# Raw projection rows, roots on VectorE and a re-ordered sorted stage in a Mamba block with a mixture of experts

## Chip, cores and metric

The kernel runs on one core of one Trainium2 chip. The metric is device time in microseconds of one execution. The runs shown of the kernel before took 400.78, 400.90 and 401.97 us, with a median of 400.9.

## The reference

One layer is computed for 32 sequences of 256 tokens with 128 features, 8192 tokens in all, in float32.

The first half is a state-space block. A projection gives two halves of 256 features. The first goes through a causal convolution of four taps and a SiLU, and then through a linear recurrence with 16 states per feature, summed with C. It is multiplied by the SiLU of the second half and projected back to 128 features. The input is added, and a layer norm without scale follows (epsilon 1e-5).

The second half is a mixture of experts on that normalised row x:

```
mu = mean(x); var = mean((x - mu)^2)
h = (x - mu) / sqrt(var + 1e-5) * gamma + beta
shared = silu(h @ sw1.T) @ sw2.T              # ternary weights, 256 hidden features
probs = softmax(h @ router_w.T)               # 8 experts
routed = probs[top] * (silu(h @ ew1[top].T) @ ew2[top].T)
out = layernorm(x + shared + routed)
```

Each row passes its own best expert only. Since x is already normalised, the second norm needs only the variance of the first: with v the variance of the projected row, x has the factor k = (v + eps)^-1/2, h the factor ((1 + eps) v + eps^2)^-1/2, and the two differ by a ratio close to one.

## The kernel before, in words

Five engines run their own instruction lists and meet at semaphores; the order of each list is written out by hand. TensorE is PE in the profile, VectorE DVE, ScalarE ACT, GpSimd POOL, and SyncE (SP) issues loads. The kernel has four stages: convolution, recurrence, projection and sorted experts.

**Projection stage.** It handles 16 blocks k of 512 tokens, four tiles of 128 rows each. For each block TensorE multiplies the gate input (`x2`, L476) two blocks ahead, and projects (`project`, L494 and L496) into two PSUM banks, one pair for even and one for odd blocks; each tile takes 128 columns of the row and 8 router columns. The pair comes free again when the rows (`c_z`) and router columns (`c_lg`) of the block two before have left. ScalarE computes the gates (`gates`, L687), adds the bias to the input (`add_out_bias`, L693) and keeps prepared expert weights (`keep_w`, L722). VectorE multiplies rows and gates (`gate_mul`, L975), takes mean and variance of each tile from PSUM (L1137, L1141), and gathers rows for the block three ahead (`gather`, L967).

Then comes the chain of a block. VectorE writes the variance with its epsilon (`var_a`, L1146). GpSimd raises it to the power -1/2 (`root`, L1355, into `kk`). VectorE scales the router columns with it (`shift_and_logits`, L1155). ScalarE scales the rows into `z_rows` (`normalise`, L705), which frees the bank.

**Routing.** The blocks form three batches, blocks 0 to 4, 5 to 9 and 10 to 15. Routing a batch is a chain of 29 steps on VectorE, each with one to three small operations and a wait on the step before (`r`, semaphore `r_dve`): steps 0 to 5 find the best expert (`first_choice`, L1008 to L1022), steps 6 to 22 the slot of every row (`place_rows`, L1032 to L1081), steps 23 to 28 the queue of pages (`queue_pages`, L1087 to L1109). In between TensorE counts rows (`count`, L504 to L507, after step 5) and spreads the queue (`spread_queue`, L511, after step 27), and ScalarE takes exponentials (L710). In batches 0 and 1 the steps stand between the block's own work (`beside`). The last batch has steps 0 to 5 before the sorted stage and the others within it (`in_between`). GpSimd also raises a ratio to 1/2 per batch (`widths`, L1360), a column of the row that goes along.

**Sorting.** GpSimd scatters each tile of rows to its slots in a page table in memory by one indirect DMA (`sort_rows`, L1376), 64 in all. They stand in its list between the roots: four of batch 0 after each root of blocks 7 to 11, three of batch 1 after each of blocks 12 to 14, the rest after the last root. A row has 131 words: 128 features, its number, its probability and the width.

**Sorted stage.** There are 71 pages of 128 rows that share an expert. Pages 0 to 12 need batch 0, pages from 13 batch 1 and pages from 33 batch 2 (`FIRST`). SyncE loads the pages in order (L345) into a ring of 48; page j waits for the turn of page j - 8's group and, where a batch begins, for all its scatters. TensorE transposes a group of four pages (`turn`, L527; group j/4 + 1 in loop j), and in loop j runs `up(j)` (L554, L557) and `down(j - 2)` (L568, L571), each 0.9 us or so. ScalarE takes the hidden layer's SiLU (`hidden`, L759), scales and shifts the turned group (`keep_h`, L731), and finishes rows (`finish`, L767). VectorE copies the page's expert weights (`fetch`, L1180, four pages ahead), adds the shared and the routed part (L1209, L1215), and takes the statistics of the last norm (L1223 to L1254). GpSimd scatters finished pages to the output (L1393). The output of `down` alternates between two banks, 5 and 7, in the first ten pages, and then takes three.

Of the kernel before, what the change touches and what calls it, by code (L numbers as in the profile page):

```python
# [32 lines left out]
ROW = DM + 3  # L33
# [32 lines left out]
def build(nc, xT, in_wT, in_w_nat, in_b, conv_w, conv_b, a_log, b_par, c_par, log_dt, out_wT, out_w_nat, out_b,  # L66
# [4 lines left out]
    with ExitStack() as ctx:  # L71
# [68 lines left out]
        var_a = [sb(f"var_a{r}", [P, TB]) for r in range(2)]  # L140
        kk = sb("kk", [P, NT])
# [3 lines left out]
        half_neg = sb("half_neg", [P, TB])  # L145
        half_pos = sb("half_pos", [P, MAXT])
# [69 lines left out]
        def part(at, width):  # L216
            return scratch[:, 1024 + at:1024 + at + width]

        mx, best, posf, total, ratio = (part(24 * m, 24) for m in range(5))
# [31 lines left out]
            "r_dve", "r_exp", "r_pe", "r_cst", "r_sinv", "fill_in", "unused", *(f"scat{b}" for b in range(NB)),  # L251
            "w_in1", "w_in2", "w_q", "w_sub", "w_s", "w_t", "w_c",
            *(f"d_in{r}" for r in range(ZS)), "d_t", "d_h", "d_w", "d_up", "d_act", "d_o", "d_f1", "d_f", "d_st", "d_ag", "d_rt", "d_nb", "d_y",
# [98 lines left out]
        def _(pe):  # L352
# [130 lines left out]
            def project(k):  # L483
# [92 lines left out]
            pe.wait_ge(S["c_z"], NT - TB)  # L576
# [18 lines left out]
        def _(act):  # L595
# [141 lines left out]
            for k in range(NBLK):  # L737
# [6 lines left out]
                if k >= 1:  # L744
                    normalise(k - 1)
# [7 lines left out]
            normalise(NBLK - 1)  # L753
# [28 lines left out]
        @block.vector  # L782
        def _(dve):
# [214 lines left out]

            def first_choice(b, s):
# [3 lines left out]
                if s == 0:  # L1003
                    dve.wait_ge(S["c_lg"], R_BLK[b + 1])
                    dve.wait_ge(S["r_cst"], 12)
                    if b:
                        dve.wait_ge(S["r_sinv"], b)
                    r(v.tensor_tensor(lg, lg, over_t(l_bias[:, :], n), ALU.add))  # L1008
                    r(v.tensor_scalar(ratio[:, 0:n], mv[:, t0:t1, 1], EPS, None, ALU.add))
                elif s == 1:  # L1010
                    r(v.tensor_reduce(mx[:, 0:n], by_t(lg), AX.X, ALU.max))
                    r(v.reciprocal(ratio[:, 0:n], ratio[:, 0:n]))
                elif s == 2:
                    r(v.tensor_tensor(hot, lg, over_e(mx[:, 0:n], n), ALU.is_equal))
                    r(v.tensor_scalar(ratio[:, 0:n], ratio[:, 0:n], -EPS, 1.0 + EPS, ALU.mult, ALU.add))
# [105 lines left out]
            def beside(k, m):  # L1121
# [12 lines left out]
            def moments(k):  # L1134
                dve.wait_ge(S["c_out"], k + 1)
# [328 lines left out]
```

## Time and profile before

| | |
|---|---|
| time of the profiled execution | 401.37 us |
| its span, first to last instruction | 399.4 us |
| mean granted TensorE clock | 0.964 |
| PE busy | 355.6 us (89%) |
| DVE busy | 302.6 us (76%) |
| ACT busy | 236.2 us (59%) |
| POOL busy | 196.2 us (49%) |
| chain that ended last | PE 73%, POOL 11%, DVE 9%, issue 4% |

The busy shares are means over four stages with different limits, so the table alone does not name a bound. The chain that ended last is followed back from the last instruction; POOL is on it in the projection stage and in the tail. A matmul's end is modelled, so consecutive rows of PE overlap. In the timeline, a bracket behind a row gives the idle time of the engine before it and what ended that.

### The profile page before, as it was taken

What the parts mean: (1) busy time and instruction counts of PE and PEld (TensorE: products, weight loads), DVE (VectorE), ACT (ScalarE), POOL (GpSimd) and SP (SyncE); (2) the same over time, 40 slices, a digit from 0 to 9 for tenths busy, and PEclk for the clock granted to TensorE, in tenths of its full rate; (3) what the DMA queues carried; (4) which work ended last, traced back from release to release, by engine and by line L of the source; (5) the groups of instructions that cost most, each with busy time, mean ns of one, the idle gap of its engine ahead of it and who ended that gap; (6) DMA issues with size and microseconds to landing.
All of it is one profiled execution on the core that took longest, in us unless ns stands there. A gap on an engine that the chain in (4) does not pass through costs nothing.

```text
span 399.4 us, 8348 instructions
## 1 busy us (share of the span) xinstructions
PE 355.6 (89%) x2684; PEld 265.3 (66%) x2684; DVE 302.6 (76%) x1050; ACT 236.2 (59%) x465; POOL 196.2 (49%) x216
## 2 busy tenths in 40 slices
PE   9999999999999899998785839899999999999900
PEld 3444444344444577785655739899999999999900
DVE  7989986577777898988677564977877877888840
ACT  5998484555554679796554453335665566567520
POOL 2432333421100022337887887677777745447771
PEclk9999999999999999999998997999999999999955
DMA  5226690395500021111221421233233222211110
GB/s 158 78 28 137 130 145 10 113 267 200 213 2 2 29 80 53 54 55 53 92 57 40 108 62 55 67 95 91 76 102 87 82 71 79 68 55 48 53 49 17
DMA packets 46970, 32.58 MB, mean 82 GB/s; under 512 B 26720, under 2 KB 39776, under 8 KB 46928
## 3 DMA queue, kind: packets, MB, share of 16 engines
q1 hardware_dynamic: 41168, 18.01, 19.6%
q0 software_dynamic: 5184, 13.78, 9.7%
q8 instruction: 21, 0.34, 0.4%
q10 hardware_dynamic: 576, 0.27, 0.3%
q14 instruction: 21, 0.17, 0.1%
HBM read 16.16 MB, written 13.77 MB: 75 GB/s over the span
## 4 chain that ended last, share of the span: by engine, by line
PE 73%; POOL 11%; DVE 9%; issue 4%; ACT 1%; POOLq 0%; DVEq 0%; ACTq 0%
PE bank L392 12%; PE bank L557 8%; PE bank L568 7%; PE bank L571 7%; PE bank L554 7%; POOL sorted_rows L1376 7%; PE bank L415 5%; PE bank L433 5%; PE bank L398 4%; PE bank L476 4%; PE bank L444 4%; PE bank L496 3%; POOL kk L1355 2%; PE bank L494 2%; PE bank L527 2%
## 5 line engine op out<-in xcount | busy, mean ns | idle before, releaser
L1393 POOL DMA_INDIRECT out<-u_reg,e_reg x71 | 69.3, 976 | 36.3 <-ACT u_reg L767 23.5
L759 ACT ACTIVATE u_reg<-bank 128x512 f32<-128x512 f32 x71 | 42.5, 598 | 61.3 <-PE bank L557 60.8
L1376 POOL DMA_INDIRECT sorted_rows<-t_reg,slot x64 | 66.2, 1035 | 20.3 <-issue 17.8
L392 PE MATMUL bank<-work,late 128*128 128x512 f32 (+3 forms) x112 | 50.2, 590 | 0.0
L1355 POOL TENSOR_TENSOR kk<-var_a,half_neg 128x4 f32<-128x4 f32 x16 | 16.5, 1031 | 64.0 <-DVE var_a L1146 63.8
L1320 POOL TENSOR_TENSOR work<-work 128x512 f32<-128x512 f32 x18 | 23.0, 1276 | 49.1 <-DVE work L847 49.0
L557 PE MATMUL bank<-u_reg 128*128 128x128 f32 x284 | 44.9, 281 | 1.8 <-DVE u_reg L1180 1.8
L554 PE MATMUL bank<-u_reg 128*128 128x128 f32 x284 | 44.1, 279 | 2.0 <-ACT t_reg L705 2.0
L568 PE MATMUL bank<-u_reg 128*128 128x128 f32 x284 | 43.8, 277 | 0.0
L571 PE MATMUL bank<-u_reg 128*128 128x128 f32 x284 | 43.8, 277 | 0.0
L1209 DVE SCALAR_TENSOR_TENSOR u_reg<-e_reg,bank 128x128 f32<-128x128 f32 x71 | 24.6, 347 | 25.0 <-PE bank L571 23.6
L496 PE MATMUL bank<-w_ext,work 128*128 128x136 f32 x256 | 41.1, 284 | 0.0
L554 PEld LDWEIGHTS bank<-u_reg 128*128 128x128 f32 x284 | 38.4, 196 | 2.2 <-issue 2.2
L557 PEld LDWEIGHTS bank<-u_reg 128*128 128x128 f32 x284 | 37.8, 194 | 2.6 <-DVE u_reg L1180 2.4
L392 PEld LDWEIGHTS bank<-work,late 128*128 128x128 f32 x112 | 21.2, 190 | 27.0 <-issue 26.0
L568 PEld LDWEIGHTS bank<-u_reg 128*128 128x128 f32 x284 | 37.8, 194 | 0.2 <-issue 0.2
L571 PEld LDWEIGHTS bank<-u_reg 128*128 128x128 f32 x284 | 37.9, 194 | 0.0
L1180 DVE COPY u_reg<-u_reg 128x512 f32 x71 | 31.3, 444 | 7.8 <-issue 6.6
L494 PE MATMUL bank<-x_ext,e_reg 128*128 128x136 f32 x128 | 26.8, 292 | 10.2 <-DVE work L975 5.1
L767 ACT ACTIVATE u_reg<-u_reg,late 128x128 f32<-128x128 f32 x71 | 33.0, 485 | 4.8 <-DVE late L1254 4.8
L496 PEld LDWEIGHTS bank<-w_ext,work 128*128 128x128 f32 x256 | 35.5, 195 | 0.0
L705 ACT ACTIVATE t_reg<-bank,kk 128x128 f32<-128x128 f32 x64 | 18.3, 371 | 26.8 <-DVE logits L1155 26.8
(211 smaller groups left out, 727.0 us busy)
## 6 DMA issues: line engine op xcount, KB each, us to landing
work<-xT SPq DMA_DIRECT2D x32, 256.0 KB, 2.8
sorted_rows<-o_reg POOLq DMA_DIRECT2D x6, 786.0 KB, 4.0
e_reg<-sorted_rows SPq DMA_DIRECT2D x71, 65.5 KB
out<-u_reg,e_reg POOLq DMA_INDIRECT x71, 2.2
t_reg<-t_reg SPq DMA_DIRECT2D x8, 128.0 KB, 3.2
work<-ew SPq DMA_DIRECT2D x8, 128.0 KB, 4.0
t_reg<-ew SPq DMA_DIRECT2D x1, 1024.0 KB, 11.1
sorted_rows<-t_reg,slot POOLq DMA_INDIRECT x64, 2.4
```

Of the source, the lines that this page charges most:

```text
L392: mm(tap_columns(at, tap), w_taps[:, tap * P:(tap + 1) * P], seen_columns(xT_sb[k % XR], tap), start=(tap == 3), stop=False)
L494: mm(out_tile(k, j), xb[k % 3][:, cols], x_ext[:, :], start=True, stop=False)
L496: last = mm(out_tile(k, j), yT[k % 3][h][:, cols], w_ext[:, h, :], start=False, stop=(h == NH - 1))
L554: mm(bank[2 + j % 3][:, h * P:(h + 1) * P], w1T[:, h * P:(h + 1) * P], moving, start=True, stop=True)
L557: last = mm(bank[2 + j % 3][:, FF + h * P:FF + (h + 1) * P], ws[j % WS][:, 0, h * P:(h + 1) * P], moving, start=True, stop=True)
L568: mm(bank[D_BANK[j]][:, 0:DM], hs[j % 4][:, h * P:(h + 1) * P], w2T[:, h * P:(h + 1) * P], start=(h == 0), stop=(h == FH - 1))
L571: last = mm(bank[D_BANK[j]][:, DM:2 * DM], hs[j % 4][:, FF + h * P:FF + (h + 1) * P], ws[j % WS][:, 1, h * P:(h + 1) * P], start=(h == 0), ...
L759: af(hs[j % 4], bank[2 + j % 3][:, :], ACT.Silu).then_inc(S["d_act"], 1)
L767: af(yt[j % YR], fb[j % FR], ACT.Identity, bias=norm[n % NRING][:, 4, m:m + 1], scale=norm[n % NRING][:, 2, m:m + 1]).then_inc(S["d_y"], 1)
L1180: v.tensor_copy(ws[j % WS], routed[:, :, bass.ds(at, FF)]).then_inc(S["d_w"], 1)
L1376: g.indirect_dma_start(sorted_rows, bass.IndirectOffsetOnAxis(ap=slot[:, t:t + 1], axis=0), z_rows[:, t, :], None).then_inc(S[f"scat{b}"], 16)
L1393: g.indirect_dma_start(out, bass.IndirectOffsetOnAxis(ap=zs[j % ZN][:, DM:DM + 1].bitcast(I32), axis=0), yt[j % YR], None).then_inc(S[f"d_ ...
```

## The change

The projected rows leave PSUM unscaled. ScalarE copies the four tiles of a block into `z_rows` and the router columns into `logits` (`leave_bank`), as soon as the block is projected. VectorE takes the statistics from `z_rows`, one block later. It computes both roots of a whole batch by an integer first guess and three Newton rounds (`root_inputs`, `root_step`), and scales the batch's logits (`scale_logits`). Both roots travel with the row, which gets 132 words. For block 15 alone GpSimd computes the roots (`last_root`), between the 14th and 15th scatter of batch 1. A page is scaled by its rows' root when it has been loaded (`scale_page`, ScalarE, six pages ahead), before its turn. In the sorted stage the turn moves from loops 0, 4, ... to 2, 6, ..., `fetch` moves ahead of the routed addition, `down(0)` stands before the wait for block 15, and the last batch's routing starts in page 1 and is spread over pages 1 to 9.

```diff
-ROW = DM + 3
+ROW = DM + 4
@@ TensorE
-                    pe.wait_ge(S["c_z"], TB * (k - 1))
+                    pe.wait_ge(S["c_z"], k - 1)
...
-                    pe.wait_ge(S[f"d_in{j % ZS}"], 16 * (j // ZS + 1))
+                    pe.wait_ge(S["d_z"], j + 1)
...
             for j in range(NPOS + 2):
                 if j == 2:
-                    pe.wait_ge(S["c_z"], NT)
+                    down(0)
+                    pe.wait_ge(S["c_z"], NBLK)
                     pe.wait_ge(S["c_lg"], NBLK)
                 if j < NPOS:
                     up(j)
-                if j % LOAD == 0 and j // LOAD + 1 < NG:
+                if j % LOAD == 2 and j // LOAD + 1 < NG:
                     turn(j // LOAD + 1)
-                if j == 1:
+                if j >= 3:
+                    down(j - 2)
+                if j == 6:
                     count(NB - 1)
-                if j >= 2:
-                    down(j - 2)
-                if j == 8:
+                if j == 12:
                     spread_queue(NB - 1)
@@ ScalarE
-            def normalise(k):
-                act.wait_ge(S["c_lg"], k + 1)
+            def leave_bank(k):
+                act.wait_ge(S["c_out"], k + 1)
...
-                for j in range(TB):
-                    t = TB * k + j
-                    af(z_rows[:, t, 0:DM], out_tile(k, j), ACT.Copy, scale=kk[:, t:t + 1]).then_inc(S["c_z"], 1)
+                af(z_rows[:, cols, 0:DM].rearrange("p (n j) w -> p n j w", n=2), raw[:, :, :, 0:DM], ACT.Copy)\
+                    .then_inc(S["c_z"], 1)
+                af(logits[:, :, cols].rearrange("p e (n j) -> p n j e", n=2), raw[:, :, :, DM:XW], ACT.Copy)\
+                    .then_inc(S["c_lg"], 1)
+            def scale_page(j):
+                act.wait_ge(S[f"d_in{j % ZS}"], 16 * (j // ZS + 1))
+                af(zs[j % ZN][:, 0:DM], zs[j % ZN][:, 0:DM], ACT.Copy, scale=zs[j % ZN][:, DM + 3:DM + 4]).then_inc(S["d_z"], 1)
...
-                    normalise(k - 1)
+                    leave_bank(k - 1)
+                if k == NBLK - 2:
+                    for j in range(LOAD):
+                        scale_page(j)
...
-            normalise(NBLK - 1)
...
                     hidden(j)
-                    if j % LOAD == 0 and j // LOAD + 1 < NG:
+                    if j == 0:
+                        leave_bank(NBLK - 1)
+                        for m in range(LOAD, LOAD + 2):
+                            scale_page(m)
+                    if j % LOAD == 2 and j // LOAD + 1 < NG:
                         keep_h(j // LOAD + 1)
-                if j == 1:
+                if j == 4:
                     exponentials(NB - 1)
                 for t in range(NPOS):
                     if F_AT[t] == j:
                         finish(t)
+                if j + LOAD + 2 < NPOS:
+                    scale_page(j + LOAD + 2)
@@ VectorE
+            def root_inputs(b, from_block, to_block):
+                x = root_views(b, from_block, to_block)[0]
+                tiles = slice(TB * from_block, TB * to_block)
+                dve.wait_ge(S["r_dve"], n_r[0])
+                dve.wait_ge(S["c_ag"], tiles.stop)
+                r(v.tensor_scalar(x[:, 0, :], mv[:, tiles, 1], 1.0 + EPS, EPS * EPS, ALU.mult, ALU.add))
+                r(v.tensor_scalar(x[:, 1, :], mv[:, tiles, 1], EPS, None, ALU.add))
+            def root_step(b, s, to_block):
+                x, h, y, t = root_views(b, R_BLK[b], to_block)
+                dve.wait_ge(S["r_dve"], n_r[0])
+                if s == 1:
+                    r(v.tensor_scalar(h.bitcast(I32), x.bitcast(I32), 1, None, ALU.arith_shift_right))
+                elif s == 2:
+                    r(v.tensor_scalar(y.bitcast(I32), h.bitcast(I32), -1.0, float(0x5f3759df), ALU.mult, ALU.add))
+                elif s % 3 == 0:
+                    r(v.tensor_tensor(h, x, y, ALU.mult))
...
+            def scale_logits(b):
...
+                dve.wait_ge(S["c_lg"], R_BLK[b + 1])
+                if b == NB - 1:
+                    dve.wait_ge(S["c_k"], 1)
+                r(v.tensor_tensor(logits[:, :, t0:t1], logits[:, :, t0:t1], over_e(y[:, 0, :], n), ALU.mult))
+                r(v.tensor_tensor(t[:, 0, :], x[:, 0, :], y[:, 0, :], ALU.mult))
+                r(v.tensor_copy(z_rows[:, t0:t1, DM + 3], y[:, 0, :]))
...
-                    if 0 <= g <= 5:
-                        route(b, g)
-                    elif 17 <= g <= 38:
-                        route(b, g - 11)
-                    elif g == 45:
+                    if 9 <= g <= 13:
+                        for s in range(3 * (g - 9), min(3 * (g - 8), ROOT_STAGES + 1)):
+                            batch_root(b, s)
+                    elif 14 <= g <= 16:
+                        route(b, 2 * (g - 14))
+                        route(b, 2 * (g - 14) + 1)
+                    elif 21 <= g <= 36:
+                        for s in range(6 + 3 * (g - 21) // 2, min(6 + 3 * (g - 20) // 2, 28)):
+                            route(b, s)
+                    elif g == 52:
                         route(b, 28)
...
+                if k:
+                    moments(k - 1, k)
...
+            dve.wait_ge(S["w_c"], 9)
+            for j in range(WS):
+                fetch(j)
+            root_inputs(NB - 1, R_BLK[NB - 1], NBLK - 1)
+            for s in range(1, ROOT_STAGES):
+                root_step(NB - 1, s, NBLK - 1)
+            moments(NBLK - 1, NBLK)
+            root_inputs(NB - 1, NBLK - 1, NBLK)
...
-            for stage in range(6):
-                route(NB - 1, stage)
             def in_between(j, m):
+                slot_at = 4 * j + m
+                if slot_at == 4:
+                    scale_logits(NB - 1)
+                elif 5 <= slot_at <= 10:
+                    route(NB - 1, slot_at - 5)
+                elif 16 <= slot_at <= 37:
+                    route(NB - 1, slot_at - 10)
+                elif j == 13 and m == 2:
                     route(NB - 1, 28)
...
                 if j < NPOS:
                     add_shared(j)
+                if j + WS < NPOS:
+                    fetch(j + WS)
+                if j < NPOS:
+                    add_routed(j)
...
-                if j + WS < NPOS:
-                    fetch(j + WS)
@@ GpSimd
-            for k in range(NBLK):
-                root(k)
...
+            def last_root():
...
+                g.tensor_tensor(y, x, half_neg.rearrange("p (m t) -> p m t", m=2), ALU.pow).then_inc(S["c_k"], 1)
...
+            row_numbers()
+            sort_rows(0, 0, 20)
+            sort_rows(1, 0, 14)
+            last_root()
...
-            sort_rows(1, 9, 20)
-            widths(2)
+            sort_rows(1, 14, 20)
             sort_rows(2, 0, 24)
@@ tables
-D_BANK = [(5, 7)[j % 2] if j < 10 else 5 + j % 3 for j in range(NPOS)]
+D_BANK = [(7, 5)[j % 2] if j < 16 else 5 + j % 3 for j in range(NPOS)]
```

## Rows read from the trace of the kernel before

**Rows 1.** Stretches: us, busy by engine (instructions), TensorE clock, DMA share, GB/s.
```profile
161.00:229.30 68.30, 56.95 (x357) 45.69 (x355) 52.02 (x230) 43.29 (x94) 47.07 (x40) 0.98 0.23 66
229.30:240.80 11.50, 4.71 (x29) 4.40 (x28) 6.51 (x25) 6.69 (x14) 9.21 (x10) 0.88 0.24 65
...
265.60:378.90 113.30, 113.29 (x1009) 112.92 (x1007) 89.63 (x429) 68.89 (x137) 75.35 (x77) 1.00 0.26 75
```
**Rows 2.** Waits, 161 to 230 us: total us, times, longest.
```profile
DVE logits L1155 <- POOL kk L1355: 14.9, 6, 4.1
```
**Rows 3.** Timeline of GpSimd: start us, us, engine, line, operation.
```profile
187.27 1.04 POOL L1355 TENSOR_TENSOR kk<-var_a,half_neg 128x4 f32<-128x4 f32 x1
188.51 2.06 POOL L1376 DMA_INDIRECT sorted_rows<-t_reg,slot  x1 [0.20 <-issue]
...
248.87 4.40 POOL L1360 TENSOR_TENSOR t_reg<-o_reg,half_pos 128x24 f32<-128x24 f32 x1
255.44 1.03 POOL L1376 DMA_INDIRECT sorted_rows<-t_reg,slot  x1 [2.16 <-DVE o_reg L1087]
...
284.86 0.95 POOL L1376 DMA_INDIRECT sorted_rows<-t_reg,slot  x1 [0.30 <-issue]
```
**Rows 4.** Timeline of TensorE, projection stage and start of the sorted stage.
```profile
137.51 0.40 PE L494 MATMUL bank<-x_ext,e_reg 128*128 128x136 f32 x2
...
142.01 0.40 PE L494 MATMUL bank<-x_ext,e_reg 128*128 128x136 f32 x2
...
228.83 0.63 PE L496 MATMUL bank<-w_ext,work 128*128 128x136 f32 x4
...
238.70 1.01 PE L504 MATMUL bank<-o_reg,late 128*128 128x192 f32 x2 [4.77 <-DVE o_reg L1022]
...
257.50 0.60 PE L527 MATMUL bank<-ident,e_reg 128*128 128x128 f32 x4
257.93 0.61 PE L568 MATMUL bank<-u_reg 128*128 128x128 f32 x4
```
**Rows 5.** Groups of ScalarE in the projection stage: count, busy us, mean ns, idle.
```profile
L717 ACT ACTIVATE e_reg<-e_reg,scales 128x128 f32<-128x128 f32 x18 | 5.6, 401 | 0.0
L722 ACT ACTIVATE u_reg<-bank 128x512 f32<-128x512 f32 x9 | 5.5, 607 | 0.0
```
**Rows 6.** Timeline of VectorE, blocks 9 to 13.
```profile
188.45 1.22 DVE L975 TENSOR_TENSOR work<-work 128x1024 f32<-128x1024 f32 x1
...
190.39 0.36 DVE L1141 BATCH_NORM_AGGREGATE mv<-stats 128x2 f32<-128x6 f32 x4
...
190.99 1.30 DVE L967 STREAM_TRANSPOSE work<-u_reg 128x512 f32<-128x512 f32 x2
...
195.58 1.22 DVE L975 TENSOR_TENSOR work<-work 128x1024 f32<-128x1024 f32 x1
...
200.26 1.29 DVE L967 STREAM_TRANSPOSE work<-u_reg 128x512 f32<-128x512 f32 x2
...
202.78 1.22 DVE L975 TENSOR_TENSOR work<-work 128x1024 f32<-128x1024 f32 x1
...
208.07 0.13 DVE L1052 TENSOR_TENSOR o_reg<-o_reg 128x16 f32<-128x16 f32 x1
...
212.36 0.15 DVE L1055 TENSOR_TENSOR o_reg<-o_reg 128x8 f32<-128x8 f32 x1
...
219.64 0.17 DVE L1155 TENSOR_TENSOR logits<-bank,kk 128x32 f32<-128x32 f32 x1
```
**Rows 7.** Timeline of VectorE in the tail, two dependent steps.
```profile
383.14 0.16 DVE L1248 SCALAR_TENSOR_TENSOR late<-late 128x3 f32<-128x3 f32 x1
383.34 0.16 DVE L1250 SCALAR_TENSOR_TENSOR late<-late 128x3 f32<-128x3 f32 x1
```
**Rows 8.** DMA issues of the page: KB each, us to landing.
```profile
u_reg<-in_w_nat SPq DMA_DIRECT2D x1, 64.0 KB, 2.7
...
sorted_rows<-t_reg,slot POOLq DMA_INDIRECT x64, 2.4
```

More of the change, by code:

```diff
@@ L217, in part @@
             return scratch[:, 1024 + at:1024 + at + width]
-        mx, best, posf, total, ratio = (part(24 * m, 24) for m in range(5))
+        mx, best, posf, total = (part(24 * m, 24) for m in range(4))
+        rt_x, rt_h, rt_y, rt_t = (part(768 + 48 * m, 48) for m in range(4))
         v2 = part(128, 16).bitcast(I32)
@@ new lines, in root_step @@
+            def root_step(b, s, to_block):
[7 more added lines that the diff above has]
+                    r(v.tensor_tensor(h, x, y, ALU.mult))
+                elif s % 3 == 1:
+                    r(v.scalar_tensor_tensor(out=t, in0=h, scalar=-0.5, in1=y, op0=ALU.mult, op1=ALU.mult))
+                else:
+                    r(v.scalar_tensor_tensor(out=y, in0=t, scalar=1.5, in1=y, op0=ALU.add, op1=ALU.mult))
@@ L999, in first_choice, with batch_root @@
+            def batch_root(b, s):
+                if s == 0:
+                    root_inputs(b, R_BLK[b], R_BLK[b + 1])
+                elif s < ROOT_STAGES:
+                    root_step(b, s, R_BLK[b + 1])
+                else:
+                    scale_logits(b)
             def first_choice(b, s):
@@ L1190, in _ @@
                 beside(k, 0)
-                if k == NBLK - 1:
-                    dve.wait_ge(S["w_c"], 9)
-                    for j in range(WS):
-                        fetch(j)
-                moments(k)
-                if k + 3 < NBLK:
-                    gather(k + 3, 0)
-                beside(k, 10)
-                if k + 3 < NBLK:
-                    gather(k + 3, 1)
-                beside(k, 11)
-                shift_and_logits(k)
+                if k:
+                    moments(k - 1, k)
+                else:
+                    for m in range(1, 10):
+                        beside(0, m)
+                for h in range(NH):
+                    if k + 3 < NBLK:
+                        gather(k + 3, h)
+                    beside(k, 10 + h)
+                beside(k, 12)
+                beside(k, 13)
+            dve.wait_ge(S["w_c"], 9)
[6 more added lines that the diff above has]
+            root_inputs(NB - 1, NBLK - 1, NBLK)
             def add_shared(j):
@@ L1255, in row_root @@
                                            op1=ALU.mult).then_inc(S["d_nb"], 1)
-            for stage in range(6):
-                route(NB - 1, stage)
             def in_between(j, m):
-                stage = 6 + 4 * j + m
-                if stage <= 27:
-                    route(NB - 1, stage)
-                elif j == 9 and m == 2:
+                slot_at = 4 * j + m
[6 more added lines that the diff above has]
+                elif j == 13 and m == 2:
                     route(NB - 1, 28)
@@ L1351, in _ @@
             pool.wait_ge(S["fill_in"], 16 * (PAGES // FILL))
-            def root(k):
-                pool.wait_ge(S["c_u"], k + 1)
-                g.tensor_tensor(kk[:, TB * k:TB * (k + 1)], var_a[k % 2][:, :], half_neg[:, :], ALU.pow).then_inc(S["c_k"], 1)
-            def widths(b):
-                pool.wait_ge(S["r_dve"], r_at(b, 2))
-                n = TB * ROUTE[b]
-                g.tensor_tensor(z_rows[:, R_TILE[b]:R_TILE[b + 1], DM + 2], ratio[:, 0:n], half_pos[:, 0:n],
-                                ALU.pow).then_inc(S["r_sinv"], 1)
+            def last_root():
+                n, cols = R_TILE[NB] - R_TILE[NB - 1], slice(TB * (NBLK - 1) - R_TILE[NB - 1], TB * NBLK - R_TILE[NB - 1])
+                x, y = (ap[:, 0:2 * n].rearrange("p (m t) -> p m t", m=2)[:, :, cols] for ap in (rt_x, rt_y))
+                pool.wait_ge(S["r_dve"], r_at(NB - 1, 0) - R_STEPS[0] - SCALE_OPS)
+                g.tensor_tensor(y, x, half_neg.rearrange("p (m t) -> p m t", m=2), ALU.pow).then_inc(S["c_k"], 1)
             def row_numbers():
@@ L1408 @@
 EDGES = 8
-R_STEPS = (2, 2, 2, 2, 1, 1, 1, 2, 3, 1, 1, 1, 1, 1, 1, 2, 2, 2, 2, 2, 2, 3, 3, 1, 2, 3, 1, 2, 2)
+ROOT_STAGES = 12
+SCALE_OPS = 3
+ROOT_OPS = 2 + ROOT_STAGES - 1 + SCALE_OPS
+R_STEPS = (2, 1, 1, 2, 1, 1, 1, 2, 3, 1, 1, 1, 1, 1, 1, 2, 2, 2, 2, 2, 2, 3, 3, 1, 2, 3, 1, 2, 2)
 def r_at(b, s):
     more = (s >= 25) + (s >= 26) if b == NB - 1 else 0
-    return 2 + b * sum(R_STEPS) + sum(R_STEPS[:s + 1]) + more
-D_BANK = [(5, 7)[j % 2] if j < 10 else 5 + j % 3 for j in range(NPOS)]
+    more += 2 if b == NB - 1 else 0
+    return 2 + b * (sum(R_STEPS) + ROOT_OPS) + ROOT_OPS + sum(R_STEPS[:s + 1]) + more
+D_BANK = [(7, 5)[j % 2] if j < 16 else 5 + j % 3 for j in range(NPOS)]
 D_PREV = [max((i for i in range(j) if D_BANK[i] == D_BANK[j]), default=-1) for j in range(NPOS)]
```

79 lines of the change are left out of this document (24 added, 55 removed).

## The prediction

> **What bounds the kernel now.** I read the busy table in stretches first. TensorE is full from 265.6 to 378.9 us, but in the routing stretch of the projection stage (blocks 5 to 15, 161.0 to 229.3) it is busy 56.95 of 68.3 us, and around the start of the sorted stage 4.71 of 11.5, at a clock of 0.88 [rows 1]. Next the waits: in the routing stretch VectorE's scaled router columns (L1155) wait 14.9 us for GpSimd's roots (L1355) [rows 2]. Then GpSimd's timeline: each root stands in one in-order queue behind four scatters of sorted rows, 23 of which in a row take 29.4 us, 1.28 each (255.44 to 284.86) [rows 3]. So each block goes round GpSimd's root, VectorE's logits, ScalarE's normalised rows and the release of the bank to TensorE: 11 blocks in 68.3 us, 6.2 each, where an early block takes 4.50 (137.51 to 142.01) [rows 4]. In the sorted stage TensorE is the bound; GpSimd has to deliver pages 13 to 32 (batch 1) and 33 to 70 (batch 2) in time.
>
> **The change part by part.** The sum is made on the profiled execution: span 399.4 us, time 401.37, so 1.97 lies around the span; the median of the runs is 400.9, 0.47 less. E is the end of block 15's projection, now 229.3 (228.83 and four matmuls) [rows 4].
>
> *Raw rows leave the bank.* Two ScalarE copies replace four scaled ones. The 128x512 copy is bounded by the 0.607 us of the same shape (L722) [rows 5]; the 128x32 copy by the 128x128 one below it, 0.40, and nothing. Both wait for the projection alone, so the bank no longer hangs on GpSimd. TensorE's own floor for blocks 5 to 15 is 56.95 less 1.4 (a mean clock of 0.98 over 68.3 us, [rows 1]) less some 2 for overlapping ends: 53.2 is what I take. The first five blocks (23.5 us, against 5 x 4.50) win 0.8 of their 1.0.
>
> *Roots move to VectorE.* A quiet block now costs it 188.45 to 192.29, 3.84 us [rows 6]; without the variance step (0.13) it is 3.7. Per batch come two inputs, eleven dependent steps and three scalings. Dependent small operations start 0.20 apart (383.14, 383.34) [rows 7]; independent ones, as the four aggregates at 190.39, 0.09 to 0.10 apart [rows 6]. So a root costs 13 x 0.20 + 0.6 = 3.2, with ends of 1.6 and 4.5 if the wider tiles take 0.1 or 0.3 each. First choice: 195.58 to 200.26 less the quiet 2.54 is 2.14 [rows 6]; three small operations leave (0.35), one comes, and steps in pairs expose some 0.2: 2.1. Placing: 202.78 to 208.12 less 3.84 is 1.5, and 212.36 to 219.64 less 3.84 is 3.44 [rows 6]; 1.5 steps per slot expose 0.6: 5.5. The three iterations after a batch's last block thus cost 3 x 3.7 + 3.2 + 2.1 + 5.5 = 21.9. Gated rows are each iteration's first act (1.2). They come for block 9 at 1.3 + 21.9 + 1.2 = 24.4 after block 5's start; TensorE alone would be there after 4 x 4.94 + 1.4 = 21.2: 4.94 is 4.50 and four transposes, 0.44 (like 257.50 to 257.93); the 1.4 is a count and a queue spread, four matmul pairs of some 0.3 to 0.4 (a pair of 192 columns took 1.01 at half clock) [rows 4]. The count, queued before block 7 on TensorE, takes about 2.1 of that wait and the gated rows the rest. I take 3.0 per batch, 6.0 for two; ends 0 and 12. E becomes 161.0 - 0.8 + 53.2 + 6.0 = 219.4: **9.9 us earlier**.
>
> The Trainium skill (VectorE: DVE Perf Modes, "The DRAIN you can't avoid") says a semaphore between chained VectorE operations costs nothing extra. Rows 7 against rows 6, 0.20 against 0.10, speak otherwise here; by the rule a root would be some 1.6 us and the sum 381.7, the first rival's lesser form, which keeps a part of its chance from this.
>
> *GpSimd's new order: 20 rows of batch 0, 14 of batch 1, the last root, 6, 24, then the outputs.* Batch 0's slots come at about 180, its rows end by 206 to 209 and are loaded before block 15 (216). Batch 1's slots come in block 12's iteration, 10 us before E; its 14 rows (17.9, plus about 1 of collisions) end at E + 9. The last root, 128x8, lies between 1.04 (128x4) and 4.40 (128x24) [rows 3]: 1.7 by the nearer end, so E + 10.7 to 11.3. On VectorE the scaling of batch 2's logits waits for it at page 1, natural at E + 7.6; behind it stand page 2's addition and the weight copy for page 6, which TensorE wants at E + 10.4 and gets at E + 14: **a wait of 3.6**. The last six rows end at E + 18.9; their landing is 2.4, the load of 13 is 2.7 by a 64 KB load [rows 8]: page 13 at E + 24. On ScalarE its scaling stands between hidden 7 (E + 18.8 with that wait) and hidden 8, which up 10 needs at E + 22.6: hidden 8 ends at 24.9, **a wait of 2.3**, and 1 more until page 15 is scaled, half of which is covered.
>
> *Sorted stage.* From 265.6 to 378.9 TensorE does 59 ups, 61 downs and 14 turns of 0.44: 0.893 per up or down [rows 1]. Up to the third turn (now loop 10) that is 19 x 0.893 + 2 x 0.44 + a count of 1.0 = 18.9; with waits of 3.6, 2.3 and 0.5 and hidden 0's start 0.6, E + 25.9. Now the turn for pages 12 to 15 stands in loop 8 at 257.50, E + 28.2, after a stall of 4.77 for the last routing and at half clock [rows 4]. After it, 121.4 us less two loops (3.8) remain: 117.6. Batch 2's slots come at page 8, E + 28; 24 rows take 30.7, landing and load 5.1: page 33 at E + 63.8, hidden 29 and page 35's scaling after it, and the turn of loop 30 at E + 65 instead of 63.9: 1.3. Thereafter ScalarE, busy 68.89 of 113.3 us for some 60 pages [rows 1], 1.15 a page, takes on the new scaling, 0.40 by the 128x128 one [rows 5]: 1.55 of 1.9, hidden; in the last loops that finish two rows the cover is gone, up to 0.4 in each of four. Copying weights earlier is nothing while VectorE has its 23.7 idle us of 113.3 [rows 1]. TensorE ends at E + 25.9 + 117.6 + 1.3 = E + 144.8 against E + 149.6: **4.8 us**. The tail is as now, 399.4 - 378.9 = 20.5: outputs start by E + 60, 71 x 1.28 end them at E + 151 at the earliest, before the tail's end.
>
> Sum: 399.4 - 9.9 - 4.8 = 384.7; plus 1.97 is 386.7, less 0.47: **386.2 us**.
>
> **Rivals.**
> 1. *Chains cost less.* If dependent steps start 0.10 apart, the loss per batch falls from 3.0 to under 1 and E to 215: 381.7. If the last root also ends before page 1's scaling wants it, the 3.6 and 2.3 go: 375.8. For: the aggregates' spacing. Against: rows 7, and GpSimd's 14 rows cannot start before batch 0's 20 end.
> 2. *GpSimd's rows run late.* A scatter that met the gating product (L975, 188.45) took 2.06 instead of 0.96 (188.51) [rows 3, 6]. Each of some seven meetings can cost 1.1; I took 2. With 5 more, pages 13 and 33 and the last root slip by as much, and TensorE's longer waits bring the clock of now, 0.88 in the stretch with the 4.77 wait, at 1.2 instead of 2.4 GHz for part of it: a pair of 128x192 matmuls takes 1.01 us after it, and some 4 us are lost [rows 1, 4]. 386.2 + 5 + 4 is 395.
> 3. *Slower: GpSimd's queue becomes the bound of the sorted stage.* If rows beside VectorE's two-operand work took 2.06 + 0.30 throughout, batch 2's 24 rows would take 26 us more, page 33 and every page behind it: 412. It decides from about 1.9 a row (24 x 0.6 eats the 14.7). Against it: 24 rows at 1.28 beside just that work [rows 3]. The Trainium skill (SBUF — State Buffer, "Who interferes with whom") infers that a tensor_tensor does not hold up descriptor generation; the 2.06 at 188.51 lies on the gating product and differs, so this keeps a small chance.
> 4. *Nothing.* If something else (the gates' ring, ScalarE's table loads after a batch) sets the routing blocks at 6.2, the sorted gain and the added waits cancel: about 400.9.
>
> **How the numbers follow.** Forecast 0.53 (its own range 381 to 391), rival 1 0.22, rival 2 0.15, rival 3 0.06, rival 4 0.04. The range 376 to 396 takes in the first two rivals and leaves out some 0.17. Faster by over 0.3% (1.2 us, about what a measurement tells from no change) is 0.53 + 0.22 + 0.13 = 0.88, since 0.02 of rival 2 is put past the old time; within 0.3% 0.04; slower 0.08.
>
> **What would show it.** Right: no GpSimd releaser in the blocks' waits; projections about 4.9 apart except after blocks 6 and 8, 11 and 13; E near 219; GpSimd's last root near E + 11, with VectorE's logits waiting for it; ScalarE waiting for a page load near pages 13 and 33. Wrong: E over 224 (VectorE or ScalarE heavier than summed), scatters over 1.5 us apart, TensorE waiting in every fourth page later on, or a tail longer than 20.5.

## The result and the profile after

The changed kernel takes 394.81 us (median of 4 runs, 393.67 to 395.74) against 401.44 for the kernel before on the same chip (4 runs): ratio 0.983 [0.981, 0.985], 6.6 us. The forecast was 386.2 from 400.9: the direction held and the time lies in the stated range, but the gain is 6.6 where 14.7 was forecast. The profiled execution has a span of 392.9 (time 394.75). As before, E is the end of block 15's projection, taken as the start of its last four matmuls plus 0.46.

| part | before | forecast | after |
|---|---|---|---|
| start of block 5 | 161.0 | 160.2 | 160.6 |
| E | 229.3 | 219.4 | 225.8 |
| E to TensorE's end | 149.6 | 144.8 | 146.2 |
| tail | 20.5 | 20.5 | 20.9 |

The span is 8.2 longer than the forecast's 384.7: 6.4 in E, 1.4 in the sorted stage, 0.4 in the tail.

First the busy table in three stretches of the changed kernel, which answers to [rows 1]: the routing blocks, the first 36 us of the sorted stage, and the rest.

```profile
core 0: us, PE busy (x) PEld busy (x) DVE busy (x) ACT busy (x) POOL busy (x), PEclk, DMA share, GB/s
160.63:225.81 65.18, 58.01 (x357) 47.22 (x356) 56.70 (x246) 40.90 (x80) 31.59 (x29) 0.95 0.25 72
225.81:261.90 36.09, 30.59 (x238) 29.46 (x237) 29.16 (x144) 18.20 (x38) 17.87 (x18) 0.91 0.21 59
261.90:371.50 109.60, 108.77 (x974) 108.37 (x973) 88.41 (x410) 82.04 (x186) 79.00 (x81) 1.00 0.28 79
```

From 261.9 TensorE is full but for 0.8, so nearly all that went otherwise is in the first two stretches. Next, rows picked out of TensorE's timeline, as in all timelines below (start, duration, shape, idle before with its releaser): starts of blocks 5, 8, 9 and 10, the count of each early batch, and block 14, the first turn (L525) and block 15.

```profile
160.63 0.40 PE L492 MATMUL bank<-x_ext,e_reg 128*128 128x136 f32 x2
173.42 0.54 PE L502 MATMUL bank<-o_reg,late 128*128 128x160 f32 x2 [3.20 <-DVE o_reg L1072]
175.47 1.11 PE L494 MATMUL bank<-w_ext,work 128*128 128x136 f32 x4
181.38 0.40 PE L492 MATMUL bank<-x_ext,e_reg 128*128 128x136 f32 x2
187.04 0.47 PE L492 MATMUL bank<-x_ext,e_reg 128*128 128x136 f32 x2
192.05 0.40 PE L492 MATMUL bank<-x_ext,e_reg 128*128 128x136 f32 x2
204.40 0.54 PE L502 MATMUL bank<-o_reg,late 128*128 128x160 f32 x2 [2.75 <-DVE o_reg L1072]
218.27 0.47 PE L492 MATMUL bank<-x_ext,e_reg 128*128 128x136 f32 x2 [0.38 <-DVE work L987]
222.16 0.91 PE L525 MATMUL bank<-ident,e_reg 128*128 128x128 f32 x3 [0.71 <-ACT e_reg L726]
222.96 0.47 PE L492 MATMUL bank<-x_ext,e_reg 128*128 128x136 f32 x2
225.35 0.63 PE L494 MATMUL bank<-w_ext,work 128*128 128x136 f32 x4
```

GpSimd's roots are gone from the blocks' waits, as forecast: nothing answers to the 14.9 us of [rows 2]. But block 9 starts 26.4 us after block 5 and block 14 26.2 after block 10, where 24.2 was forecast. What the eye catches is the count's waits (3.20 and 2.75) and the projection behind the first at 1.2 GHz: four matmuls at 175.47 take 1.11, the same four 0.63 at 225.35.

VectorE in the same blocks (gating products for blocks 6, 7 and 9, a batch's root between the first two, and the product for block 14):

```profile
162.13 1.23 DVE L987 TENSOR_TENSOR work<-work 128x1024 f32<-128x1024 f32 x1 [0.70 <-ACT work L686]
164.02 0.87 DVE L1192 BATCH_NORM_STATS2 stats<-t_reg 128x6 f32<-128x128 f32 x4 [0.66 <-ACT t_reg L702]
168.81 0.20 DVE L1032 SCALAR_TENSOR_TENSOR o_reg<-o_reg 128x40 f32<-128x40 f32 x1
169.04 0.33 DVE L1042 TENSOR_TENSOR logits<-logits,o_reg 128x160 f32<-128x160 f32 x1
169.45 1.22 DVE L987 TENSOR_TENSOR work<-work 128x1024 f32<-128x1024 f32 x1
174.61 0.48 DVE L1082 TENSOR_TENSOR_SCAN o_reg<-late,bank 128x160 f32<-128x160 f32 x1 [0.64 <-PE bank L505]
185.71 1.18 DVE L987 TENSOR_TENSOR work<-work 128x1024 f32<-128x1024 f32 x1
216.88 1.24 DVE L987 TENSOR_TENSOR work<-work 128x1024 f32<-128x1024 f32 x1
```

From 164.02 to 186.89 VectorE is idle for longer than 0.1 only once, for 0.64. That is the quieter, and as the runs show the true, reading of the same blocks.

In the sorted stage, TensorE's waits up to the fourth turn and behind it, then ScalarE at the first turn and around page 4:

```profile
237.53 0.71 PE L555 MATMUL bank<-u_reg 128*128 128x128 f32 x4 [1.03 <-DVE u_reg L1218]
239.01 0.33 PE L525 MATMUL bank<-ident,e_reg 128*128 128x128 f32 x1 [0.55 <-ACT e_reg L726]
241.20 0.47 PE L525 MATMUL bank<-ident,e_reg 128*128 128x128 f32 x1 [1.86 <-ACT e_reg L726]
241.47 1.06 PE L566 MATMUL bank<-u_reg 128*128 128x128 f32 x4
251.88 0.60 PE L525 MATMUL bank<-ident,e_reg 128*128 128x128 f32 x4
258.76 0.70 PE L509 MATMUL bank<-o_reg,late 128*128 128x256 f32 x2 [1.82 <-DVE o_reg L1154]
293.83 0.33 PE L525 MATMUL bank<-ident,e_reg 128*128 128x128 f32 x1 [0.83 <-ACT e_reg L726]
```

```profile
221.70 0.99 ACT L726 ACTIVATE e_reg<-e_reg 128x128 f32<-128x128 f32 x3 [0.70 <-DMA e_reg<-sorted_rows]
234.03 1.28 ACT L710 ACT_TABLE_LOAD   x1
238.30 0.36 ACT L710 ACTIVATE logits<-logits 128x192 f32<-128x192 f32 x1 [2.98 <-DVE o_reg L1068]
238.57 0.39 ACT L726 ACTIVATE e_reg<-e_reg 128x128 f32<-128x128 f32 x1
238.97 1.28 ACT L765 ACT_TABLE_LOAD   x1
240.76 0.39 ACT L726 ACTIVATE e_reg<-e_reg 128x128 f32<-128x128 f32 x1
```

ScalarE loads the exponential's table, waits 2.98 for batch 2's logits, and loads the old table again, 234.03 to 240.25. The scaling of page 10 stands behind the wait (238.57) and that of page 11 behind the second load (240.76), so the third turn stops for 0.55 + 1.86, and TensorE goes on at 1.2 GHz (1.06 for four matmuls at 241.47). The fourth turn, for pages 12 to 15, comes at E + 26.1, where E + 25.9 was forecast, but for another reason than the forecast gave.

GpSimd (the third of batch 0's rows, the first and the third of batch 1's, the last root):

```profile
185.91 1.83 POOL L1416 DMA_INDIRECT sorted_rows<-t_reg,slot  x1 [0.30 <-issue]
214.32 0.97 POOL L1416 DMA_INDIRECT sorted_rows<-t_reg,slot  x1 [2.75 <-DVE o_reg L1137]
216.87 0.97 POOL L1416 DMA_INDIRECT sorted_rows<-t_reg,slot  x1 [0.30 <-issue]
232.88 1.71 POOL L1402 TENSOR_TENSOR o_reg<-o_reg,half_neg 128x8 f32<-128x8 f32 x1
```

### The profile page after: what moved, and what is told of

Same layout as the page of the kernel before. It is cut to its first block and busy times, and to the rows that moved or that the text cites. A ratio compares the mean times of both kernels' runs of the same rounds, so it can differ in the third digit from the quotient of the medians.

```text
span 392.9 us, 8367 instructions
## 1 busy us (share of the span) xinstructions
PE 354.8 (90%) x2684; PEld 265.0 (67%) x2684; DVE 309.2 (79%) x1062; ACT 249.7 (64%) x504; POOL 171.3 (44%) x197
## 5 line engine op out<-in xcount | busy, mean ns | idle before, releaser
L1426 POOL DMA_INDIRECT out<-u_reg,e_reg x71 | 70.2, 989 | 28.1 <-ACT u_reg L773 14.4
L765 ACT ACTIVATE u_reg<-bank 128x512 f32<-128x512 f32 x71 | 42.3, 596 | 40.7 <-PE bank L555 40.3
L390 PEld LDWEIGHTS bank<-work,late 128*128 128x128 f32 x112 | 21.2, 190 | 27.0 <-issue 26.0
L686 ACT ACTIVATE work<-bank,small 128x512 f32<-128x512 f32 x32 | 20.2, 684 | 24.9 <-PE bank L474 24.1
L671 ACT ACTIVATE u_reg<-bank 128x512 f32<-128x512 f32 x32 | 17.4, 594 | 24.4 <-PE bank L442 24.4
L474 PE MATMUL bank<-work,w_in 128*128 128x512 f32 x64 | 30.3, 595 | 1.5 <-ACT work L686 1.5
```

The costliest lines, as they stand in the source:

```text
L390: mm(tap_columns(at, tap), w_taps[:, tap * P:(tap + 1) * P], seen_columns(xT_sb[k % XR], tap), start=(tap == 3), stop=False)
L474: last = mm(bank[h][:, :], w_in[:, DI + h * P:DI + (h + 1) * P], xT_sb[k % 2], start=True, stop=True)
L765: af(hs[j % 4], bank[2 + j % 3][:, :], ACT.Silu).then_inc(S["d_act"], 1)
L1426: g.indirect_dma_start(out, bass.IndirectOffsetOnAxis(ap=zs[j % ZN][:, DM:DM + 1].bitcast(I32), axis=0), yt[j % YR], None).then_inc(S[f"d_ ...
```

## The experiments

Runs e1 to e6 and e10 are single edits of the changed kernel, e7 to e9 join several; ratios are against the kernel before on the same chip. "5 to 9" and "10 to 14" are the times between the starts of those blocks, the sorted part is E to TensorE's end, each from the one profiled execution. In the four kernels with the same operations of VectorE in these rounds and the same count (changed, e2, e3, e10), "5 to 9" agrees to 0.1 us, and so does "10 to 14". By the ratio alone, e5 and e6 are not clear of the changed kernel: their intervals overlap with its own. The diffs are shortened; comments and dots stand for code left out.

| run | ratio [95%] | 5 to 9 | 10 to 14 | E | sorted part |
|---|---|---|---|---|---|
| changed kernel | 0.9831 [0.9808, 0.9853] | 26.4 | 26.2 | 225.8 | 146.2 |
| e1 count free | 0.9776 [0.9752, 0.9800] | 25.7 | 25.4 | 223.9 | 146.1 |
| e2 warm | 0.9832 [0.9807, 0.9857] | 26.4 | 26.2 | 224.7 | 146.5 |
| e3 early choice | 0.9823 [0.9790, 0.9855] | 26.4 | 26.1 | 225.3 | 144.7 |
| e4 late exponentials | 0.9746 [0.9711, 0.9781] | 27.1 | 27.0 | 228.0 | 142.7 |
| e5 late queue | 0.9792 [0.9764, 0.9821] | 25.1 | 25.1 | 224.0 | 147.1 |
| e6 short chain | 0.9786 [0.9759, 0.9813] | 26.6 | 25.5 | 224.8 | 146.0 |
| e7 joined | 0.9700 [0.9673, 0.9726] | 24.3 | 23.5 | 221.2 | 145.4 |
| e8 joined, earlier root | 0.9657 [0.9632, 0.9681] | 24.3 | 23.5 | 221.2 | 143.7 |
| e9 root on VectorE | 0.9616 [0.9593, 0.9639] | 24.3 | 23.6 | 221.5 | 141.3 |
| e10 no page scaling | 0.9749 [0.9723, 0.9774] | 26.4 | 26.2 | 224.4 | 142.0 |

**e1, the count waits for nothing.**

```diff
 def count(b):
-    pe.wait_ge(S["r_dve"], r_at(b, 5)); hot = route_rows(0, b)
+    hot = turn_hot   # batches 0 and 1: a constant choice made by GpSimd
```

> Changed kernel, but the counts of batches 0 and 1 (and the choice that their places use) take a constant choice, tile t to expert t mod 8, so TensorE's count waits for nothing; VectorE still works out the true choice in its old places (output differs in the routing of batches 0 and 1). Changed kernel: E (end of block 15's projection) 225.8, time 394.8. Theory A, the count's wait and the half clock behind it are the whole excess: 3.20 + 2.75 of waits and 1.4 + 1.2 of half clock come back, E 217 to 218.5, time 386 to 388. Theory B, VectorE's own work is next in line: block 8's gating product now ends at 179.65 and can move up only by the 0.64 that VectorE waited for the count, so block 8 starts near 179 instead of 181.4, 2.4 per batch: E 220.5 to 221.5, time 389.5 to 391 (up to 1 more if the first turn waits longer for its page loads). Theory C, the excess is elsewhere: E above 224.5, 394 to 395.5.

Measured 392.33. Theory A falls: both waits of the count are gone, and block 9 starts 0.7 sooner after block 5, where theory A needs some 4. No case met the numbers: E and the time lie between those of B and those of C. TensorE waits for the gating product of block 8 in its place, and block 9's product starts at 185.33, against 185.71:

```profile
179.43 0.47 PE L493 MATMUL bank<-x_ext,e_reg 128*128 128x136 f32 x2 [2.66 <-DVE work L994]
186.66 0.47 PE L493 MATMUL bank<-x_ext,e_reg 128*128 128x136 f32 x2
```

What came back, 0.7 and 0.9 a batch, is about the 0.64 and 0.74 that VectorE had waited for the counts. My figures for theory B were too hopeful: they followed block 8, and block 9's product is the one that decides.

**e2, TensorE kept busy through the count's wait.**

```diff
 def count(b):
+    for m in range(3): mm(bank[6], ident, w_in, start=True, stop=True)   # batches 0, 1
     pe.wait_ge(S["r_dve"], r_at(b, 5))
```

> Changed kernel with three 128x512 matmuls of no use put before the count of batches 0 and 1, about 0.86 us each, so that TensorE works through most of the wait of 3.20 and 2.75 and should not fall to 1.2 GHz. If the half clock after the wait costs TensorE time that nothing else hides: block 7 to 8 falls from 6.4 to about 5.0 to 5.5 (block 8's gating product, which ends at 179.65, is then the limit) and block 12 to 13 alike: E 223 to 224, time 392 to 393.2. If the half clock is hidden by VectorE's later products: E 225.3 to 226, time 394.2 to 395.5. If the extra matmuls delay the count: 395.5 to 397.

Measured 394.07. The wait at the count shrinks to 0.63 and the projection behind it runs at 2.4 GHz (0.63 for four matmuls), and block 9 stands where it was, now waiting for its gating product:

```profile
173.28 0.54 PE L507 MATMUL bank<-o_reg,late 128*128 128x160 f32 x2 [0.63 <-DVE o_reg L1077]
174.87 0.63 PE L494 MATMUL bank<-w_ext,work 128*128 128x136 f32 x4
186.92 0.47 PE L492 MATMUL bank<-x_ext,e_reg 128*128 128x136 f32 x2 [1.34 <-DVE work L992]
```

So the slower clock behind the count is hidden by VectorE's round: the ratio is the same, 0.9832 and 0.9831 with intervals of 0.0025 on either side.

**e3, root and choice in one piece before the gathers.**

```diff
-if 9 <= g <= 13: ...three root steps a slot
-elif 14 <= g <= 16: ...two choice steps a slot
+if g == 9: all root steps, the scaling, all six choice steps
```

> Changed kernel, but VectorE makes a batch's root, scaled logits and first choice in one piece right after the last block's aggregates, ahead of the two gathers and the next gating product. The choice then ends about 170.2 instead of 173.4, when TensorE gets to the count (170.2); the gating product behind it comes about 2.1 later, 172.6 instead of 170.6. Theory A or B: block 7 starts near 172.7 instead of 175.0 with no half clock, block 8 near 179 instead of 181.4 by VectorE's work: E 220.5 to 222, time 390 to 391.5. If the later gating product merely takes the place of the count's wait, clock included: E 224.5 to 226.5, time 394 to 396.

Measured 393.33: the count waits 1.15 and 0.63 instead of 3.20 and 2.75, blocks 7 and 8 come earlier, and block 9 starts at 187.04, to the hundredth as before the edit:

```profile
187.04 0.47 PE L492 MATMUL bank<-x_ext,e_reg 128*128 128x136 f32 x2 [1.34 <-DVE work L987]
```

VectorE no longer waits for the count, but its own steps between the products for blocks 6 and 9 (162.19 to 185.71) take 22.9 instead of 22.3: the root's now follow one another with nothing between them. That the two cancel to the hundredth is chance; what decides is again the length of VectorE's round and not the count's wait. E (225.3) fell into the last case, though for a reason that it did not name; the time missed its 394 by 0.7.

**e4, batch 2's exponentials at page 6.** `if j == 4` becomes `if j == 6` in ScalarE's sorted loop.

> Changed kernel, but ScalarE takes batch 2's exponentials at page 6 instead of page 4, where it waited 2.98 us for them and held up the scaling of page 11 and so the third turn's 2.4 us and some 2 us of half clock. If that stall is paid: the wait goes, the third turn starts about 2 earlier, E + 24: time 391.5 to 393.5. If page 13, whose load then bounds the fourth turn near E + 26, takes its place: 394 to 395.3, the wait moved from the turn at 239 to 241 to a later one. If the exponentials stall again two pages later: 394.5 to 396.

Measured 391.25, 0.25 below the first case; by the two ratios that is 3.4 less than the changed kernel, and the intervals do not meet. The profiled execution is the slowest of the four (393.4): its sorted part is 3.5 shorter, its E 2.2 later. The wait of 2.98 is gone, the fourth turn comes at E + 20.7 and stops there for 0.81 + 0.44 + 0.45, and now page 13's load is what ScalarE waits for, as the prediction had it:

```profile
242.74 0.36 ACT L710 ACTIVATE logits<-logits 128x192 f32<-128x192 f32 x1
249.28 0.40 ACT L726 ACTIVATE e_reg<-e_reg 128x128 f32<-128x128 f32 x1 [3.98 <-DMA e_reg<-sorted_rows]
```

**e5, less VectorE work before block 9's product.**

```diff
-elif 21 <= g <= 36: steps 6 to 27
-elif g == 52: step 28
+elif 21 <= g <= 36: steps 6 to 22
+elif 43 <= g <= 47: steps 23 to 27, one a slot
+elif g == 62: step 28
```

> Changed kernel, but the five queue steps of batches 0 and 1 (eight small VectorE operations, 1.2 to 1.4 us from 182.98 to 184.2 in batch 0) stand behind the gating product of block R+4 (9 and 14) instead of ahead of it; the queue's spread on TensorE and the two page lists follow one block later. Count, choice and slots stay. Theory B (VectorE works without a gap from 164.0 until block 9's gating product at 185.7, and alike for block 14): that product comes 1.2 to 1.4 earlier, blocks 9 and 14 with it: block 9 to block 5 25.1 instead of 26.4, E 223 to 224, time 391.5 to 393. Theory A (count's wait and clock): no change, E 225.5 to 226, 394 to 395.3.

Measured 393.35. This is the test that tells the theories apart, and VectorE's work decides: the count still waits 3.20, and block 9 comes 25.07 after block 5 (25.1 expected), block 14 25.13 after block 10.

```profile
160.44 0.40 PE L492 MATMUL bank<-x_ext,e_reg 128*128 128x136 f32 x2
173.24 0.54 PE L502 MATMUL bank<-o_reg,late 128*128 128x160 f32 x2 [3.20 <-DVE o_reg L1072]
185.51 0.47 PE L492 MATMUL bank<-x_ext,e_reg 128*128 128x136 f32 x2 [0.72 <-DVE work L987]
```

Of E's 1.8 the sorted part gave 0.9 back, so the time missed its 393 by 0.35. Page 6's weight copy, behind the last root, was now late by 2.55 instead of 1.03.

**e6, one Newton step fewer in batches 0 and 1.** `ROOT_STAGES` goes from 12 to 9; batch 2 keeps 12. The roots are then less exact.

> Changed kernel, with one Newton step (three dependent operations of 0.23 us) fewer in the roots of batches 0 and 1. Theory B: 0.7 less VectorE work before block 9's and block 14's gating products, so both come 0.7 earlier, E 224.3 to 224.8, time 393.2 to 394. If the root is hidden by the waits for the count or ScalarE: E 225.6 to 226.2, time 394.3 to 395.3.

Measured 393.12. Batch 1 gained 0.76, as expected. Batch 0 gained nothing in this execution: its count ran at 1.2 GHz (0.90, 0.74 and 0.74 for the three pairs, against 0.54, 0.43 and 0.43; the first is shown), and VectorE waited 1.52 for it instead of 0.64.

```profile
172.87 0.90 PE L502 MATMUL bank<-o_reg,late 128*128 128x160 f32 x2 [2.51 <-DVE o_reg L1072]
```

```profile
174.94 0.49 DVE L1082 TENSOR_TENSOR_SCAN o_reg<-late,bank 128x160 f32<-128x160 f32 x1 [1.52 <-PE bank L505]
```

That is how far the clock does reach VectorE. The same happened in e4's profile (VectorE's waits there 1.31 and 1.52), which accounts for 1.5 of the 2.2 by which its E is later.

**e7, e3 to e6 together** (one Newton step fewer in all batches).

> Changed kernel with four edits together: choice right behind the root, one Newton step fewer in every batch, queue steps behind block 9's and 14's gating products, and batch 2's exponentials at page 6. If VectorE's work is the bound, blocks 9 and 14 come 2.0 earlier each and the count waits little: E 221 to 222.5 (the first turn then waits up to 3 for its page loads, which keep their time: E 223 to 224); sorted part E + 141.5 to 143: time 386 to 389. If the first turn's loads take all of it back: E 225, time 389.5 to 391 (the exponentials alone gave 391.25).

Measured 389.40, E at 221.2. E is as expected, the time is 0.4 above the upper end, and the sorted part, 145.4, is 2.4 over its 143: with E earlier, GpSimd's last root is late against it, VectorE's scaling waits 3.89 for it, and page 6's weights are 3.68 late at E + 14.2. The prediction had put 3.6 at E + 14 here, for an E of 219.4.

```profile
235.48 0.79 PE L555 MATMUL bank<-u_reg 128*128 128x128 f32 x4 [3.68 <-DVE u_reg L1219]
```

**e8, e7 with the first weight copies before block 14's moments, and the last root after 12 rows of batch 1 instead of 14.**

> As the joined kernel, and VectorE copies the first four pages' weights before block 14's moments, where it waited 2.88 us, instead of behind them, and GpSimd makes the last root after 12 rows of batch 1 instead of 14. Block 15's moments then stand at about E + 2.5 instead of 4.3 and the last root ends about 2.5 earlier against E, so page 6's weight copy is never late. If the start of the sorted stage hangs on the last root: 0.6 to 1.5 less than the joined kernel. If page 13's load bounds the turn for pages 12 to 15 whatever the root does: within 0.5 of it.

Measured 387.55. The first wait falls to 1.50 and page 13's load shows in the fourth turn, 1.89 + 0.44 + 0.45. The sorted part is 1.7 shorter than e7's at the same E, a little more than the 0.6 to 1.5 expected.

**e9, e8 with block 15's root on VectorE.**

```diff
 root_inputs(NB - 1, NBLK - 1, NBLK)
+for s in range(1, ROOT_STAGES): root_step(NB - 1, s, NBLK, NBLK - 1)
-sort_rows(1, 0, 12); last_root(); sort_rows(1, 12, 20)
+sort_rows(1, 0, 20)
```

> As the joined kernel with the early weight copies, but VectorE makes block 15's root too: eight more dependent steps of 0.20 to 0.23 us right behind block 15's aggregates, and GpSimd sends batch 1's 20 rows without a break. In that kernel VectorE waits 1.25 for TensorE and 1.71 for GpSimd's last root in this place, so the 1.7 us of steps stand in idle time, the scaled logits come near E + 7 instead of E + 8.6, and page 13 is loaded 1.7 to 1.9 earlier. If the sorted stage's start hangs on GpSimd (last root, then page 13's load: waits of 1.50 and 1.89 + 0.44 + 0.45 on TensorE): E + 141 to 142 instead of 143.7, time 385 to 386.5. If VectorE's steps hold up the first pages' additions and weight copies instead: E + 143.5 to 145, time 387.5 to 389.

Measured 385.85 (385.52 to 385.92): the fastest here, 2.2% under the changed kernel by the two ratios (0.9616 / 0.9831). The wait for page 6's weights is gone and page 13's falls to 1.09 + 0.44 + 0.45 (its first part and the queue's spread are shown):

```profile
242.30 0.33 PE L525 MATMUL bank<-ident,e_reg 128*128 128x128 f32 x1 [1.09 <-ACT e_reg L726]
249.63 0.70 PE L509 MATMUL bank<-o_reg,late 128*128 128x256 f32 x2 [0.98 <-DVE o_reg L1152]
```

**e10, no page scaling.** TensorE's turn waits for the load (`d_in`) instead of `d_z`; `scale_page` does nothing.

> Changed kernel, but ScalarE doesn't scale the pages of the sorted stage; TensorE turns the raw pages as soon as they are loaded (rows are not normalised in the output). Changed kernel: E + 146.2, ScalarE 0.39 us for each of 71 pages. If the scaling is hidden as forecast, except where it stands behind the exponentials (the third turn's 0.55 + 1.86 and the half clock behind it) and behind page 33's load (0.83): E + 142 to 143.5, time 391 to 392.5. If ScalarE's added 28 us also hold up the later loops or the last finishes: E + 140 to 141.5 or a shorter tail than 20.9, time 389 to 390.5. If another wait takes the turn's place: E + 145.5 to 146.5, 394 to 395.3.

Measured 390.92, 0.1 under the first case. Of the 4.2 that the sorted part is shorter, 2.8 lie in its first stretch (33.3 us here, 36.1 in the changed kernel), where the exponentials' stall was; in the steady part the table of stretches shows ScalarE with 14 us less to do and TensorE 1.1 better off (108.50 here, 109.60 in the changed kernel), of which page 33's wait is 0.83:

```profile
224.43:257.70 33.27, 28.64 (x239) 27.28 (x238) 28.83 (x144) 13.66 (x22) 19.11 (x19) 1.00 0.24 66
257.70:366.20 108.50, 108.50 (x976) 108.50 (x975) 88.43 (x410) 67.75 (x135) 78.81 (x81) 1.00 0.28 80
```

## Why the prediction was off

**The step that failed** is "I take 3.0 per batch, 6.0 for two": the mechanism was right, VectorE's round of three iterations limits blocks 9 and 14, and its size was wrong; E came over 224, as the prediction's own sign of being wrong has it. Against the prediction's own floor of 21.2 the loss is 5.2 and 5.0, so 4.2 of the 6.4 us that E is late. Term by term for batch 0, block 5's start to block 9's:

- from block 5's start to the first gating product 1.50 (forecast 1.3);
- VectorE's work from that product to block 9's, 162.13 to 185.71 less 0.66 and 0.64 of idle: 22.3 (forecast 21.9). The chains were well priced: dependent steps 0.23 apart (168.81, 169.04), a little more than the 0.20 of [rows 7]. The Trainium skill (VectorE: DVE Perf Modes, "The DRAIN you can't avoid") states from a measurement on eight copies that a semaphore after each costs nothing extra. The trace does not bear that out for small steps that wait on one another, though no run here parts the semaphore from the dependence;
- 0.66 of waiting for ScalarE's raw copy and 0.64 for the count: both left out. The prediction let VectorE wait for nobody, though the change makes its moments wait for a ScalarE copy and the placing needs a count that cannot start before VectorE's own choice;
- block 9's product and the handover 1.33 (forecast 1.2).

The sum is 26.4, not 24.4; the rest of the excess is that 24.4 - 21.2 = 3.2 was taken as 3.0. That the round is the limit is shown rather than argued by e5 (work taken out of it) against e1 and e2 (waits and clock taken off TensorE). Of the sizes, e1 shows the count's 0.64; the 0.66 behind ScalarE is read from the trace, and no run took it out.

**The floor and the first turn** make up another 1.8: the stretches outside the two rounds (block 9, and block 14 to E) took 12.6 against 10.8 forecast. Most of it, 1.4, is the first turn: from its start at 221.14 to block 15's at 222.96 it takes 1.82, where the prediction's turn is 0.44. It waits for ScalarE's scaling, and ScalarE for the loads of pages 0 and 1 (1.18 and 0.70). In e2 and e10, where TensorE's timeline shows no wait at that turn, block 14 to E takes 6.64 and 6.35 instead of 7.54. The other 0.4 may be the "some 2 for overlapping ends" taken off TensorE's busy time (2.35 by the sum), an allowance with no row behind it; no run was made on it. Block 5's start is 0.4 later than forecast.

**The sorted stage** was right in its sum up to the fourth turn (E + 26.1 for 25.9) by luck: two errors made up for each other. The forecast waits for the last root (3.6) and page 13 (2.3 + 0.5) measured 1.03 and 0, since GpSimd's rows follow VectorE's slots and not E: with E late, batch 1's rows start 11.5 before it (10 forecast) and the last root ended at E + 8.8, not E + 10.7 to 11.3. In their place stood the exponentials' stall, which the prediction put at nothing, although moving the root later moves the logits that ScalarE waits for; e4 puts it at 3.4. Once E comes earlier or that stall is gone, the forecast waits appear: the root's in e7 (3.68), page 13's in e4 (0.81 + 0.44 + 0.45) and in e8 (1.89 + 0.44 + 0.45, the forecast 2.8). After the fourth turn 1.2 was lost: 1.82 at the queue's spread, not forecast, less 0.5 at page 33, which cost 0.83 (1.3 forecast).

**What held.** The page scaling is hidden in the steady part but for page 33 (e10), the copy of 128x512 takes 0.59 and that of 128x32 0.23, the last root takes 1.71 (1.7), batch 2's rows keep 1.28 each, and so the third rival (412) and the fourth are out. The first is out with the steps' 0.23. Of the second only the collisions are there: 1.83 at 185.91 beside the gating product of 185.71, and page 13's load, behind batch 1's rows, held up nothing. Here the trace again differs from what the Trainium skill infers (SBUF — State Buffer, "Who interferes with whom"), that a tensor_tensor leaves descriptor generation alone (three of batch 0's 20 rows and one of batch 1's first 14 took 1.8 to 1.9 instead of 0.97, 3.6 us in all).

## What to carry to other kernels

When work is moved from a slow helper engine to a busy one, write out that engine's whole round between two points where it must deliver, its own new waits included, and compare that with the neighbour's round; the wait with the biggest number on the neighbour (here 3.20 at the count) may only be time that would otherwise be lost at a later wait. To find out, take work out of the round in one run and the wait out of the neighbour in another. And when a result comes later, look at every in-order engine that has a fixed place for consuming it: the exponentials' fixed place at page 4 cost half as much as the whole change gained.

## What was not expected of the hardware

Waits of one length were followed by TensorE at different levels of the clock. After 2.75 us of waiting the first pair of batch 1's count ran at full speed in the changed kernel (0.54) and only the projection behind it at 1.2 GHz; after 2.76 in e4, and after 2.51 for batch 0 in e6, that pair was already at 1.2 GHz (0.90). Which of the two it is moves VectorE's wait for the count between 0.64 and 1.52, about 0.9 us a batch, and so a part of the differences in E between these profiles. In e9, where no wait of TensorE in these blocks reaches 1, the granted clock is 1.00 in all of them.

What holds up GpSimd's rows is more regular than "beside the gating product" says. In the changed kernel every row that starts while a product runs ends 0.83 to 0.85 us after the product does: 185.91 + 1.83 is 187.74, the product ends at 186.89. A row that has begun before the product is not held: 216.87 takes 0.97, though a product starts at 216.88. So the price is set by where in the product a row happens to start, between nothing and 1.1 us in the runs here.
